# A norm's logarithm and exponential ahead of two of eight exponentials, its scaling ahead of a sum, and the last group in two parts

### What does this kernel compute?

```python
x = x + 0.5 * _L1_ffn_ref(_layernorm(x), ...)     # two layers
x = x + _L1_attn_ref(_layernorm(x), ...)          # recurrence
x = x + 0.5 * _L1_ffn_ref(_layernorm(x), ...)     # two layers

def _layer(x, wqkv, qs, ksc, wo, lg, lb, w1, b1, w2, b2):
    h = shift_token(x)                 # upper half of the channels taken one token earlier
    q, k, v = jnp.split(h @ wqkv, 3, axis=-1)          # 8 heads of 64
    q, k = l2norm(q) * qs, l2norm(k) * ksc
    q, k = rotary_xpos(q, k)
    o = local_attention(q, k, v)       # windows of 64 and the one before, softmax
    x = x + o @ wo
    h = shift_token(x)
    mu, var = h.mean(-1), h.var(-1)
    h = (h - mu) / jnp.sqrt(var + 1e-05) * lg + lb
    a, g = jnp.split(h @ w1 + b1, 2, axis=-1)
    return x + (a * jax.nn.gelu(g, approximate=False)) @ w2 + b2
```

### What was edited?

Three things change. ScalarE, in every slot that has a tile: where a norm is in the slot, its logarithm and exponential (invert_variance, or the recurrent norm's invert) come after the sixth of the tile's eight exponentials and not after the eighth. VectorE: the norm's scaling comes before the sum of squares of the tile two ahead. The last group: it no longer goes through the slots but through code of its own after them, in two parts, the first 384 tokens and the last 128; its centring takes two products with half-filled matrices, the second on z one token earlier, in place of the transfer of z; the table for Gelu is loaded once, after both parts' logarithms and exponentials; the output of the last sequence is stored in two transfers.

```diff
--- before.py
+++ after.py
+    PARTS = (slice(0, (NT - 1) * P), slice((NT - 1) * P, T))
...
+        self.halves = k.carve(2, P)
+        self.halved = sem("halved")
+        self.t_halved, self.t_summed = sem("tail_halved"), sem("tail_summed")
...
-        for g in range(self.GROUPS):
+        for g in range(self.GROUPS - 1):
...
-    SLOTS = ALL + LATE + 5
+    SLOTS = ALL + LATE + 1
...
+        centred = self.t_banks(LA_QK, LA_PT)
+        varied = self.t_banks(LA_QK + 1, LA_PT + 1)
+        gates, values = self.t_gates(), self.t_values()
+        downs = self.t_banks(LA_PT, LA_PT + 1)
+        layer, b = DEPTH - 1, B - 1
+        def t_centre(p):
+            cols = self.PARTS[p]
+            first = max(cols.start, 1)
+            pe.wait_ge(self.attended, self.ALL - 1 + p)
+            if p == 0:
+                pe.wait_ge(self.halved, 4)
+                pe.wait_ge(self.squared, self.ALL)
+                pe.wait_ge(self.cos_made, self.ALL)
+                pe.wait_ge(self.sin_made, self.ALL)
+            else:
+                pe.wait_ge(self.pt_first, self.ALL)
+                pe.wait_ge(self.pt_second, self.ALL)
+            nc.tensor.matmul(centred[p], self.halves[:, 0, :], self.z[:, b, cols], start=True, stop=False)
+            nc.tensor.matmul(centred[p][:, first - cols.start:], self.halves[:, 1, :], self.z[:, b, first - 1:cols.stop - 1],
+                             start=False, stop=True).then_inc(self.centred, 1)
+        def t_vary(p):
+            pe.wait_ge(self.fsquared, self.GROUPS - 1 + p + 1)
+            nc.tensor.matmul(varied[p], k.average, self.fsq[:, self.PARTS[p]], start=True, stop=True).then_inc(self.varied, 1)
+        def t_up_gate(p, c):
+            if c == 0:
+                pe.wait_ge(self.scaled, self.GROUPS - 1 + p + 1)
+                if p == 0:
+                    pe.wait_ge(self.biased, H8 * self.ALL)
+                    pe.wait_ge(self.layer_done, self.GROUPS - 1)
+            nc.tensor.matmul(gates[p][c], w.w1[:, layer, 1, c * P:(c + 1) * P], self.hn[:, self.PARTS[p]],
+                             start=True, stop=True).then_inc(self.gate_made, 1)
+        def t_up_value(p, c):
+            if p == 0:
+                pe.wait_ge(self.gelued, HB * (self.GROUPS - 1) + c + 1)
+            elif c == 0:
+                pe.wait_ge(self.flogged, self.GROUPS - 1 + 1)
+            nc.tensor.matmul(values[p][c], w.w1[:, layer, 0, c * P:(c + 1) * P], self.hn[:, self.PARTS[p]],
+                             start=True, stop=True).then_inc(self.value_made, 1)
+        def t_down(p):
+            if p == 0:
+                pe.wait_ge(self.scaled, self.GROUPS - 1 + 2)
+            else:
+                pe.wait_ge(self.flogged, self.GROUPS - 1 + 2)
+            for c in range(HB):
+                pe.wait_ge(self.gated, HB * (self.GROUPS - 1) + HB * p + c + 1)
+                last = nc.tensor.matmul(downs[p], w.w2[:, layer, c, :], self.hidden[:, c, self.PARTS[p]], start=(c == 0), stop=(c == HB - 1))
+            last.then_inc(self.down_made, 1)
+        t_centre(0)
+        project_out(self.ALL - 1)
+        t_vary(0)
+        t_centre(1)
+        for c in range(HB):
+            t_up_gate(0, c)
+        t_vary(1)
+        for c in range(HB):
+            t_up_gate(1, c)
+        for c in range(HB):
+            t_up_value(1, c)
+        for c in range(HB):
+            t_up_value(0, c)
+        t_down(0)
+        t_down(1)
+    def t_banks(self, *banks):
+        return [self.k.ps[:, bank, 0:cols.stop - cols.start] for bank, cols in zip(banks, self.PARTS)]
+    def t_gates(self):
+        wide = self.PARTS[0].stop
+        return [[self.k.ps[:, bank, 0:wide] for bank in self.UP], [self.k.ps[:, LA_QK, c * P:(c + 1) * P] for c in range(HB)]]
+    def t_values(self):
+        return [self.t_gates()[0], [self.k.ps[:, LA_QK + 1, c * P:(c + 1) * P] for c in range(HB)]]
...
             if n is not None:
-                for h in range(4, H8):
+                for h in range(4, 6):
                     exp(n, h)
             if norm is not None:
                 invert_variance(norm)
             if first is not None:
                 self.gru.before.invert(act, first)
+            if n is not None:
+                for h in range(6, H8):
+                    exp(n, h)
...
+        def t_square(p):
+            act.wait_ge(self.centred, self.GROUPS - 1 + p + 1)
+            nc.scalar.activation(self.fsq[:, self.PARTS[p]], centred[p], ACT.Square).then_inc(self.fsquared, 1)
+        def t_invert(p):
+            rstd = self.frs[:, self.PARTS[p]]
+            act.wait_ge(self.varied, self.GROUPS - 1 + p + 1)
+            act.wait_ge(self.scaled, self.GROUPS - 1)
+            nc.scalar.activation(rstd, varied[p], ACT.Ln, bias=LN_EPS).then_inc(self.flogged, 1)
+            act.wait_ge(self.flogged, self.GROUPS - 1 + p + 1)
+            nc.scalar.activation(rstd, rstd, ACT.Exp, scale=-0.5).then_inc(self.rstd_made, 1)
+        def t_gelu(p, c):
+            act.wait_ge(self.gate_made, HB * (self.GROUPS - 1) + (2 * HB if p else c + 1))
+            act.wait_ge(self.gated, HB * (self.GROUPS - 1))
+            j = HB + c
+            nc.scalar.activation(self.gel[:, c, self.PARTS[p]], gate_banks[p][c], ACT.Gelu, bias=w.b1[:, DEPTH - 1, j:j + 1]).then_inc(self.gelued, 1)
+        t_square(0)
+        copy_out(self.ALL - 1)
+        t_invert(0)
+        t_square(1)
+        t_invert(1)
+        act.preload_act_table_set("gelu_and_others")
+        for p in range(2):
+            for c in range(HB):
+                t_gelu(p, c)
...
+        nc.vector.memset(self.halves[D // 2:D, 0, :], 0.0).then_inc(self.halved, 1)
+        nc.vector.memset(self.halves[0:D // 2, 1, :], 0.0).then_inc(self.halved, 1)
+        nc.vector.tensor_copy(self.halves[0:D // 2, 0, :], k.centre[0:D // 2, :]).then_inc(self.halved, 1)
+        nc.vector.tensor_copy(self.halves[D // 2:D, 1, :], k.centre[D // 2:D, :]).then_inc(self.halved, 1)
...
                 finish(downs)
-            if ahead is not None:
-                sum_squares(ahead)
             if norm is not None:
                 scale(norm)
             if first is not None:
                 self.gru.before.scale(dve, first)
+            if ahead is not None:
+                sum_squares(ahead)
             if ups is not None:
                 for c in range(HB):
                     gate(ups, c)
             if project is not None:
                 self.gru.split(dve, project)
...
+        def t_scale(p):
+            dve.wait_ge(self.rstd_made, self.GROUPS - 1 + p + 1)
+            nc.vector.scalar_tensor_tensor(out=self.hn[:, self.PARTS[p]], in0=centred[p], scalar=k.vcol(C_LNG + layer), in1=self.frs[:, self.PARTS[p]],
+                                           op0=ALU.mult, op1=ALU.mult).then_inc(self.scaled, 1)
+        def t_sum(p):
+            cols = self.PARTS[p]
+            dve.wait_ge(self.attended, self.ALL - 1 + p)
+            dve.wait_ge(self.centred, self.GROUPS - 1)
+            nc.vector.tensor_scalar(self.zs[:, b, cols], self.z[:, b, cols], k.vcol(C_B2 + layer), 0.5, ALU.add, ALU.mult).then_inc(self.t_halved, 1)
+            dve.wait_ge(self.t_halved, p + 1)
+            nc.vector.tensor_tensor(k.x[:, b, cols], self.zs[:, b, cols], k.x[:, b, cols], ALU.add).then_inc(self.t_summed, 1)
+        def t_gate(p, c):
+            dve.wait_ge(self.value_made, HB * (self.GROUPS - 1) + (HB if p else HB + c + 1))
+            dve.wait_ge(self.gelued, HB * (self.GROUPS - 1) + HB * p + c + 1)
+            dve.wait_ge(self.down_made, self.GROUPS - 1)
+            nc.vector.scalar_tensor_tensor(out=self.hidden[:, c, self.PARTS[p]], in0=values[p][c], scalar=w.b1[:, layer, c:c + 1],
+                                           in1=self.gel[:, c, self.PARTS[p]], op0=ALU.add, op1=ALU.mult).then_inc(self.gated, 1)
+        def t_finish(p):
+            cols = self.PARTS[p]
+            dve.wait_ge(self.down_made, self.GROUPS - 1 + p + 1)
+            dve.wait_ge(self.t_summed, p + 1)
+            nc.vector.scalar_tensor_tensor(out=k.x[:, b, cols], in0=downs[p], scalar=0.5, in1=k.x[:, b, cols],
+                                           op0=ALU.mult, op1=ALU.add).then_inc(self.done, 1)
+        add_out(self.ALL - 1)
+        t_scale(0)
+        t_sum(0)
+        t_scale(1)
+        t_sum(1)
+        for p in range(2):
+            for c in range(HB):
+                t_gate(p, c)
+        t_finish(0)
+        t_finish(1)
...
-                for b in range(B):
+                for b in range(B - 1):
                     sp.wait_ge(*gate(b))
                     sp.dma_start(dram["out"][:, b, :], k.x[:, b, :]).then_inc(stored, 16)
-                sp.wait_ge(stored, 16 * B)
+                for p, cols in enumerate(local.PARTS):
+                    sp.wait_ge(local.done, 2 * B + p)
+                    sp.dma_start(dram["out"][:, B - 1, cols], k.x[:, B - 1, cols]).then_inc(stored, 16)
+                sp.wait_ge(stored, 16 * (B - 1 + len(local.PARTS)))
```

(10 more changed lines are left out.)

### What did one profiled run look like?

How to read it: one execution, slowest core, us unless ns; L and a number is a source line. 1 busy time by engine, 2 the same in 40 slices (tenths; PEclk the granted TensorE clock), 3 DMA queues, 4 the chain that set the end, 5 groups by cost and what they waited for, 6 DMA issues and landing times.

```text
span 1260.9 us, 39843 instructions
## 1 busy us (share of the span) xinstructions
PE 1156.2 (92%) x15724; PEld 696.1 (55%) x15724; DVE 902.7 (72%) x2407; ACT 888.1 (70%) x2383; POOL 603.1 (48%) x396
## 2 busy tenths in 40 slices
PE   5899999999999977799999999988998899999996
PEld 1355555555555542476666666554555565666562
DVE  2598877988887845687777777767776777777652
ACT  4666656666666637488877887777868778877872
POOL 0265655665655621465554564434343445654540
PEclk8999999999999989799999999999999999999998
DMA  5622221222222213211111111011110111121101
GB/s 160 242 61 70 73 59 53 78 61 71 72 60 62 69 28 121 51 31 31 39 39 27 39 40 30 19 30 27 30 38 18 39 26 39 39 45 22 30 22 42
DMA packets 35657, 67.24 MB, mean 53 GB/s; under 512 B 6752, under 2 KB 8032, under 8 KB 35472
## 3 DMA queue, kind: packets, MB, share of 16 engines
q1 hardware_dynamic: 35472, 64.69, 19.5%
HBM read 15.32 MB, written 1.11 MB: 13 GB/s over the span
## 4 chain that ended last, share of the span: by engine, by line
PE 73%; ACT 8%; DVE 7%; issue 5%; DMA 4%; SPq 2%; POOL 1%; DVEq 0%; ACTq 0%; POOLq 0%
PE ps L481 11%; PE ps L462 9%; PE ps L1153 7%; PE ps L1083 5%; PE ps L1116 4%; PE ps L1024 4%; PE ps L1055 4%; PE ps L1034 4%; PE ps L1095 3%; PE ps L1025 3%; PE ps L1123 3%; PE ps L1159 3%; ACT arena L1264 3%; DMA arena<-arena 2%; PE ps L489 2%
## 5 line engine op out<-in xcount | busy, mean ns | idle before, releaser
L417 POOL TENSOR_TENSOR arena<-arena 128x1024 f32<-128x1024 f32 x128 | 241.3, 1895 | 174.2 <-DVE arena L595 174.2
L538 ACT ACTIVATE arena<-arena 128x512 f32<-128x512 f32 x256 | 182.5, 714 | 136.1 <-DVE arena L581 136.1
L982 POOL TENSOR_TENSOR arena<-arena 128x1024 f32<-128x1024 f32 x64 | 121.5, 1898 | 249.0 <-DVE arena L1399 249.0
L1264 ACT ACTIVATE arena<-arena 128x128 f32<-128x128 f32 x512 | 198.2, 390 | 44.8 <-DVE arena L1391 44.5
L581 DVE CUSTOM_DVE_ANT_0 arena<-ps,arena 128x512 f32<-128x512 f32 x256 | 164.4, 688 | 45.5 <-PE ps L462 42.7
L1391 DVE CUSTOM_DVE_ANT_0 arena<-ps,near,arena 128x128 f32<-128x128 f32 x512 | 144.5, 346 | 53.3 <-PE ps L1083 53.3
L481 PEld LDWEIGHTS ps<-arena 32*64 32x64 f32 x8192 | 121.8, 131 | 74.2 <-issue 45.3
L481 PE MATMUL ps<-arena 32*64 32x128 f32 x8192 | 139.6, 276 | 20.4 <-issue 15.7
L591 DVE STREAM_TRANSPOSE arena<-arena 128x1024 f32<-128x1024 f32 x128 | 156.7, 1232 | 2.3 <-POOL arena L417 2.0
L989 POOL TENSOR_TENSOR arena<-arena 128x1024 f32<-128x1024 f32 x64 | 151.0, 2359 | 0.6 <-PE ps L1055 0.6
L462 PE MATMUL ps<-arena 64*128 64x512 f32 x512 | 143.3, 642 | 2.4 <-DVE arena L581 0.8
(11 more groups left out here) (128 smaller groups left out, 2065.6 us busy)
## 6 DMA issues: line engine op xcount, KB each, us to landing
arena<-arena SPq DMA_DIRECT2D x192, 128.0 KB, 2.4
arena<-arena SPq DMA_DIRECT2D x64, 192.0 KB, 2.5
arena<-rel_rows SPq DMA_DIRECT2D x16, 448.0 KB, 8.9
arena<-arena SPq DMA_DIRECT2D x64, 64.0 KB, 2.1
arena<-y SPq DMA_DIRECT2D x32, 128.0 KB, 2.3
arena<-arena SPq DMA_DIRECT2D x16, 127.8 KB, 2.4
arena<-in_wqkv SPq DMA_DIRECT2D x2, 768.0 KB, 6.7
x<-in_x SPq DMA_DIRECT2D x4, 256.0 KB, 5.0
```

Source lines behind the costliest of these rows:

```text
L417: nc.gpsimd.tensor_tensor(e, e, scale, ALU.mult).then_inc(self.normed, 1)
L538: nc.scalar.activation(self.e[:, r % 3, i, :], self.neg[:, i, :], ACT.Exp, bias=self.nmax[:, i:i + 1], scale=-1.0, accum_out=self.sums[:, ...
L1264: nc.scalar.activation(self.e[:, s, h, :], self.neg[:, h, :], ACT.Exp, bias=self.nmax[:, h:h + 1], scale=-1.0, accum_out=self.sums[:, s, h ...
```

### What were the times without the change?

| | |
|---|---|
| median of 3 runs | 1261.88 us (1261.85 to 1266.76) |
| the profiled execution's own time | 1262.71 us |
| its span | 1260.9 us |
| TensorE matmul busy | 1156.2 us (92%) |
| VectorE busy | 902.7 us (72%) |
| ScalarE busy | 888.1 us (70%) |
| GpSimd busy | 603.1 us (48%) |
| chain that ended last | TensorE 73%, ScalarE 8%, VectorE 7%, issue 5%, DMA 4% |
| 582 to 1231 us | TensorE 615.43 us busy of 649.00, granted clock 0.99 |
| 1231 to 1261 us | TensorE 17.96 us busy of 30.00, granted clock 0.81 |

### What was expected?

TensorE was taken to set the pace in the local-attention part, with its waits deciding. From 1261.9 us, plus 6.5 and 2 lost in the slots, minus 7 saved in the tail, it forecast 1263 us, range 1257 to 1269.

### Did it help?

Slower: a run takes 0.59% more time than it did.

The kernel became slower: 1270.66 us (median of 8 runs, 1267.26 to 1271.94) against 1262.09 us (median of 8); the ratio is 1.0059, 95% interval 1.0042 to 1.0075, so 5.3 to 9.5 us, 7.4 in the middle (the medians lie 8.6 us apart). The profiled execution took 1267.26 us, its span is 1265.3 us.

What follows compares the result with a forecast made beforehand.

Steps and rivals of the forecast that it cites:

- Step 1: Norm slots, ScalarE: the logarithm can't start before the variance product ends at 1129.91 us, so it gains only 0.24 us.
- Step 2: Norm slots, VectorE: the scaling, queued behind reciprocal and rotate_sin, starts 0.45 us later; TensorE's wait before the scores grows.
- Step 3: Slots' loss: 0.5 to 0.65 us in each of 11, about 6.5 us; about 2 us for recurrent-norm and last norm slots.
- held-up turns: Next slot: late exponentials and sums delay its exponentials and turns another half microsecond, giving 1269 us; chance of slower 0.15.
- Step 4: Tail, from z's transfer to the last addition: 14 to 15 us instead of 21.7 us, 7 us saved.

### Why was the prediction wrong?

The change puts two exponentials of a tile behind a norm's logarithm and exponential on ScalarE, puts the norm's scaling ahead of a sum of squares on VectorE, and computes the last group in two parts. It was measured 0.59% slower (0.42 to 0.75%, 1270.66 us); the prediction was 1263 us, no change, at most 1269 us.

**The cause.** The late seventh and eighth exponentials made the kernel slower. With all eight put back ahead of the norm's logarithm, and the rest of the change kept, the kernel took 1246.71 us, 1.3% less than before; with the scaling's new place undone and the exponentials kept late it took 1296.21 us; with both undone, the two-part tail alone, 1254.11 us. So the late exponentials cost 24 us on top of the early scaling, the early scaling alone gains 7 us over the tail, and the tail gains 0.66% (8 us). In the change as made the tail pays for some half of what the slots lose.

Times in one regular norm slot, in us from the start of the norm's centring:

| | norm's factor ready | reciprocal starts | scaling starts | scores start | next slot's turns start |
|---|---|---|---|---|---|
| before | 4.43 | 3.33 | 5.66 | 6.55 | 11.31 |
| the change | 4.23 | 5.03 | 6.24 | 7.13 | 12.01 |
| exponentials back | 4.43 | 3.32 | 4.53 | 5.68 | 10.45 |
| scaling back | 4.22 | 5.02 | 7.35 | 8.24 | 16.03 |
| scaling ahead of the reciprocal | 4.23 | 5.04 | 4.27 | 5.96 | 11.35 |

The factor comes 0.20 us earlier, and the reciprocal, which needs the eighth exponential, 1.70 us later. In the slot shown for the scaling put back TensorE's clock had fallen behind the wait; in a slot where it stayed at full speed the turns started at 13.02 us.

**Step 1, the logarithm can hardly start earlier: right.** It was predicted to gain 0.24 us, as the variance product ends at 1129.91 us and the logarithm had started at 1130.17. The factor came 0.20 us earlier, and ScalarE then stood 0.45 us waiting for the product.

**Step 2, the scaling is queued behind the reciprocal and rotate_sin: right in kind and nearly in size.** Predicted was a start 0.45 us later, measured 0.58 us; TensorE's waits ahead of the scores went from 8.7 to 15.2 us in the same 11 slots, 6.5 us, and with the scaling moved ahead of the reciprocal these waits all but vanished and the time fell to 1261.85 us. The Trainium skill, in "PSUM — Partial Sum Buffer", section "Engine vs sequencer instructions", says that the queues of ScalarE, VectorE and GpSimd are strict FIFO; the trace agrees: the scaling's input was ready at 4.23 us and it started at 6.24.

**Step 3, what the slots lose in all: mis-sized, and this made the prediction wrong.** The prediction counted 0.5 to 0.65 us in each of 11 slots, GpSimd's chain included, about 6.5 us, and about 2 us for the four slots of the recurrent norm and the last norm slot, 8.5 us together. From the trace of the tail alone to that of the change it was 13.0 us: 6.35 us in the nine regular steps from one group's norm to the next, 0.7 us each; 4.65 us in the five steps around the recurrent norm; and 2.0 us in the last norm slot. Two of the 11 slots lie in those five steps; at 0.7 us each the 11 slots lose 7.7 us. The other five, put at 2 us without rows of their own, lose the remaining 5.3: this is the larger miss. In the prediction's sum, 13.0 us lost and 8.4 given back would make 1266.5 us, still inside its range; the 16.5 us that the slots lose by the medians make 1270, and the 3 us between the two are taken up below under the spread.

In a regular slot the longer wait ahead of the scores is 0.59 of the 0.7 us. The rest comes by GpSimd. It normalises the probabilities as soon as the reciprocal is there, then floors the sums of squares, then rotates and normalises the keys for the next slot's turns. Before, it was done with that 9.57 us behind the start of the centring, 1.74 us ahead of the turns; in the change it was done at 11.95 us, 0.06 ahead of them. Of this delay 1.70 us come with the reciprocal (11.27 us with the scaling put back) and 0.66 with the sum of squares, which now stands behind the scaling (10.23 us with the exponentials put back). The turns' weight loads and products waited for GpSimd in 17 slots and 7.1 us against 7 slots and 4.3 us, and the turns start 0.70 us later where the scores start 0.58 later. With the scaling moved ahead of the reciprocal it was 27 slots and 18.3 us: the scores then started 0.59 us earlier than before the change, the turns no earlier (11.35 and 11.31 us), and GpSimd's chain alone ate the early scaling. The prediction had held-up turns as its way to a slower kernel, with another half microsecond, 1269 us and a chance of 0.15.

Around the recurrent norm GpSimd's delay meets VectorE. The tail alone, then the change, in the same step (start, us):

```profile
795.57 1.04 POOL L1003 TENSOR_TENSOR arena<-arena 128x512 f32<-128x512 f32 x1
796.07 1.09 DVE L769 SCALAR_TENSOR_TENSOR x<-x,vec,y 128x512 f32<-128x512 f32 x1
...
800.60 1.06 PE L1063 MATMUL ps<-consts,arena 128*128 128x128 f32 x8 [1.18 <-ACT arena L1359]
```

```profile
799.92 2.35 POOL L997 TENSOR_TENSOR arena<-arena 128x1024 f32<-128x1024 f32 x1
...
800.86 1.96 DVE L769 SCALAR_TENSOR_TENSOR x<-x,vec,y 128x512 f32<-128x512 f32 x1
...
806.25 1.06 PE L1063 MATMUL ps<-consts,arena 128*128 128x128 f32 x8 [2.08 <-ACT arena L1359]
```

An addition of the recurrence on VectorE, L769, now starts beside GpSimd's rotation and takes 1.96 us in place of 1.09, and the turns, which start 3.4 us behind its end in both, wait 2.08 us in place of 1.18. This stands in two steps, in both profiles of the change. In the profile of the tail alone TensorE's clock was low in one of these steps (0.57 over 4 us, against 1.00 in the change), so the loss there is larger than the difference of the traces.

Of the 2.0 us in the last norm slot 1.6 lie between the centring and the weighting, where TensorE's clock stood low in both profiles of the change (0.63 and 0.61) and not in that of the tail alone. It was 0.61 there in the kernel before too, so that the new orders lower it is not shown.

The granted clock behind the last norm's centring, in the change and in the tail alone (window and its length, busy time with the count for TensorE's products, its weight loads, VectorE, ScalarE and GpSimd, then granted clock, DMA share, GB/s):

```profile
1223.50:1227.90 4.40, 4.40 (x14) 2.78 (x15) 0.29 (x1) 1.36 (x5) 0.52 (x1) 0.63 0.20 74
```

```profile
1212.00:1216.40 4.40, 4.36 (x40) 3.19 (x42) 0.49 (x2) 3.17 (x12) 1.39 (x2) 1.00 0.20 77
```

**Step 4, the tail gives back 7 us: right.** From the end of the last weighting to the end of the span the tail took 18.7 us instead of 27.1, 8.4 us less, and the kernel with the tail alone was 0.66% faster.

**Spread.** The change was profiled twice, at 1267.26 and 1269.86 us. From first group to fifteenth the two agree within 0.4 us; 2.05 us of the difference lie ahead of the first norm, where the change does nothing but four small instructions. In the kernel before, the stretch of the recurrent norm had a granted clock of 0.97 in the profiled execution, in the change 1.00: a window of 15 us there in the kernel before,

```profile
960.00:975.00 15.00, 12.83 (x96) 7.65 (x96) 8.64 (x12) 11.66 (x29) 5.50 (x4) 0.89 0.09 19
```

against the whole stretch of 51 us in the change (the same columns):

```profile
958.76:1010.00 51.24, 44.98 (x406) 27.64 (x406) 35.08 (x100) 41.78 (x112) 21.28 (x16) 1.00 0.14 31
```

So the two spans, 1260.9 and 1265.3 us, understate the loss; the runs' ratio says 7.4 us. Between 13.0 us by the traces and 16.5 us by the medians for the two orders in the slots lie some 3 us. The first profiled execution of the change was 3.4 us under the median of its kernel, that of the tail alone 0.4 us under its own, and the second execution of the change, 0.8 us under the median, differs from the first mostly ahead of the first norm. So these 3 us are not seen in the slots; the intervals of the ratios (0.9901 to 0.9968 for the tail alone, 1.0042 to 1.0075 for the change) are wide enough for them, and their cause stays open.

### What carries over to other kernels?

Before something is pulled ahead in an in-order queue, ask whether its input is there earlier, and who waits for what is pushed back. Here the logarithm could gain 0.2 us at most, and the two exponentials behind it released the reciprocal, which stood ahead of the scaling on VectorE and at the head of GpSimd's chain. When a wait on the critical engine is priced, follow every consumer of what is late into the next slot: GpSimd, busy 48% of the span, had 1.74 us of slack ahead of the turns, and 2.4 us of delay used it up.

### What did the runs show of the hardware that had not been expected?

A wait on TensorE may cost more than its length. In the kernel with the scaling back, TensorE waited 2.5 us ahead of the scores in slot after slot. Behind five of the eleven waits the granted clock of the next 6.9 us was 1.00, behind five others 0.75 to 0.78, behind one 0.54, near the lower level of 1.2 GHz. Behind this last one, four stages of matmuls took 6.9 us (scores 1.98, two projections 2.00 and 1.71, turns of the probabilities 1.22) instead of 3.9 us (1.10, 1.06, 0.86 and 0.87), 3 us more for a wait of 2.5. Behind waits of 1.38 us, in two profiles of the change, the steps between groups repeated to 0.03 us but for one (0.42 us), with a granted clock of 1.00 in the groups. The length of the wait alone doesn't settle it: ahead of the last norm's centring, where TensorE waits for a transfer, waits of 1.79, 1.93, 2.06, 2.08 and 2.09 us in five profiles were followed by 0.61 to 0.63 over 4.4 us, and waits of 1.65 and 1.99 us, with the exponentials put back and in the tail alone, by 1.00. The Trainium skill, in "TensorE: Matmul & The Clock Gate", section "What's actually happening", lists two states of TensorE's clock, 1.2 GHz at half rate and 2.4 GHz. The 1.98 us against 1.10 for the same products agree with a half rate over most of them.

An instruction of VectorE may end only when GpSimd's has. The recurrence's addition L769 took 0.74 us where no GpSimd instruction was running at its start, or one with at most 0.02 us to go. Where one had 0.25 us or more to go, the addition ended 0.54 to 0.56 us behind that instruction's end, in all seven profiles: it took 1.09 us in the kernel before and in the tail alone, 1.34 us with the scaling ahead of the reciprocal, and 1.96 us in the change, where GpSimd's rotation had 1.41 us to go.
